# A decoder kernel: key bias by VectorE, a last pair without a next one, earlier evictions, split transposes

### Which function is being tuned?

```python
def front_layer_1(emb, latent):                 # softmax over the tokens, not over the context
    q = emb @ Wq + bq
    k = latent @ Wk + bk
    w = softmax((q @ k.T) / sqrt(256), axis=tokens)
    x = w @ (latent @ Wv + bv) + emb
    return layernorm(x, eps=1e-6) * gamma + beta

def decoder_step(t):                            # 6 layers, 16 heads of 64
    t = mha(ln(t), ln(t), self_mask) + t        # self-attention
    t = mha(src, ln(t), ctx_mask) + t           # cross-attention
    return t + relu(pre_ln(t) @ w1 + b1) @ w2 + b2
```

### What was edited?

- Middle front layer: the key bias times the queries is now made on 125 partitions at once (its weights are the bias column repeated 125 times, made by GpSimd), copied out by ScalarE, and added to the scores by VectorE, which also takes the maximum in the same instruction. The matmuls with ones are gone, and the exponential reads SBUF and no longer the bank.
- Last pair: everything that belongs to a next pair is left out on all engines, and the store of the output waits for the last residual alone.
- Decoder pairs: the first residual's banks are exchanged, and the order of values is 0, 1, 2, 3 where it was 0, 2, 1, 3; VectorE copies the first values out ahead of the second batch's norm.
- Decoder pairs: the evictions of the context sums (the value sums of the title) stand ahead of the row of their step, on ScalarE and VectorE.
- Decoder pairs: the sums of the next pair's first heads stand between the transposes of the two batches of the second norm.

```diff
-        fbk = [a[0:1, T2:2 * T2] for a in own]
+        fbk = [a[0:KR, T2:2 * T2] for a in own]
...
+            pool.wait_ge(front_q_loaded[1], 16 * FRONT_Q_DMAS)
+            pool.tensor_copy(bk_columns, fcol[:, 1, 1, :].unsqueeze(2).broadcast_to([P, EK, KR])).then_inc(bk_ready, 1)
...
                     if n == 1:
+                        pe.wait_ge(bk_ready, 1)
                         for e in range(EK):
-                            ins = pe.matmul(bank[0:1, T2:2 * T2], fcol[:, n, 1, e:e + 1], fqT[u][:, e, :],
+                            ins = pe.matmul(bank[0:KR, T2:2 * T2], bk_columns[:, e, :], fqT[u][:, e, :],
                                             start=e == 0, stop=e == EK - 1)
...
-                            if (k - NB) // (NU * NB) == 1:
-                                pe.wait_ge(exp_ready, at.at("exp", k - NB + 1))
-                            else:
-                                pe.wait_ge(negmax_ready, at.at("negmax", k - NB + 1))
+                            pe.wait_ge(negmax_ready, at.at("negmax", k - NB + 1))
...
-                                pe.matmul(o, ones, fbk[u][:, b * S:(b + 1) * S], start=True, stop=False)
-                                ins = pe.matmul(o, ctxT[:, ds(first + j * KR, KR)], query, start=False, stop=True)
+                                ins = pe.matmul(o, ctxT[:, ds(first + j * KR, KR)], query, start=True, stop=True)
...
-            def normed(at, n, name, a=tn):
+            def normed(at, n, name, a=tn, between=None):
...
                 for b in range(NB):
+                    if between and b == 1:
+                        between()
                     pe.wait_ge(tn_ready, at.at("tn", NB * n + b + 1))
...
-                    values(at, (0,))
+                    if not final:
...
+                        values(at, (0,))
...
-                    out_rows(at, [oT[:, c, :] for c in range(HC)], [w_o[:, c, :] for c in range(HC)], slots=OUT_SLOTS)
-                    values(at, (2, 1))
+                    out_rows(at, [oT[:, c, :] for c in range(HC)], [w_o[:, c, :] for c in range(HC)], slots=OUT_SLOTS[::-1])
+                    if not final:
+                        values(at, (1, 2))
...
-                        if t in KEY_STEPS:
+                        if t in KEY_STEPS and not final:
...
-                        if t in QUERY_STEPS:
+                        if t in QUERY_STEPS and not final:
...
-                    self_transposes(at, 0)
-                    self_transposes(at, 1)
-                    self_scores(at, 2)
-                    normed(at, 1, "proj0")
-                    self_sums(at, 0)
-                    self_transposes(at, 2)
-                    self_transposes(at, 3)
+                    if not final:
+                        self_transposes(at, 0)
+                        self_transposes(at, 1)
+                        self_scores(at, 2)
+                    normed(at, 1, "proj0", between=None if final else lambda: self_sums(at, 0))
+                    if not final:
+                        self_transposes(at, 2)
+                        self_transposes(at, 3)
...
                     out_rows(at, [hT[:, c, :] for c in range(FC)], [f_2[:, c, :] for c in range(FC)], written=1,
-                             slots=OUT_SLOTS, between=between)
-                    self_sums(at, 3)
+                             slots=OUT_SLOTS, between=None if final else between)
+                    if not final:
+                        self_sums(at, 3)
...
                     for t in range(NT + TURN_LAG):
+                        if t in TAKE_STEPS:
+                            contexts(TAKE_STEPS[t])
...
-                        if t in TAKE_STEPS:
-                            contexts(TAKE_STEPS[t])
...
-                            bank = filled(at, f"score{b}")
-                            link(at, dve.reduce_max(rtotal[0:KR, columns_of(m)],
-                                                    bank[0:KR, 0:KJ * S].rearrange("p (j s) -> p j s", j=KJ), AX.X))
-                            dve.tensor_scalar(negmax[0:KR, columns_of(m)], rtotal[0:KR, columns_of(m)], -FRONT_SCALE,
-                                              None, ALU.mult).then_inc(negmax_ready, 1)
+                            k = at.next(f"score{b}")
+                            gate(ready[f"score{b}"], at.at(f"score{b}", k + 1))
+                            for j in range(KJ):
+                                keys_of, col = slice(j * S, (j + 1) * S), NU * NB + KJ * m + j
+                                ins = dve.tensor_tensor_reduce(out=fprob[m][0:KR, keys_of], in0=banks[f"score{b}"][0:KR, keys_of],
+                                                               in1=fbk[u][:, b * S:(b + 1) * S], scale=-FRONT_SCALE,
+                                                               scalar=3.4e38, op0=ALU.add, op1=ALU.min,
+                                                               accum_out=negmax[0:KR, col:col + 1])
+                            ins.then_inc(negmax_ready, 1)
...
-                    residual(tw)
+                    residual(tw, slots=("proj1", "sum1"))
+                    if not final:
+                        values(at, 0)
                     normed(at, tw, batches=(1,))
-                    values(at, 0)
-                    values(at, 1)
-                    new_smask(it + 1)
+                    if not final:
+                        values(at, 1)
+                        new_smask(it + 1)
```

More of the change, by code:

```diff
@@ L79, in attention_layers @@
              "tr1": 3 * NU, "sum0": 3 * NU + 3 * NU // 2, "sum1": 3 + 3 * NU + 3 * NU // 2, "stats": NU, "tn": NU, "resid": 2 * NU, "negmax": 3 * NB * NU,
-             "exp": 3 * NB * NU, "prob": 3 * NB * NU, "rtotal": 0, "turned": 0, "dve": (4 * NB + 1) * NU, "pool": 2 * NU + 1, "high": 0, "tn_high": 0, "norm": 0}
+             "exp": 3 * NB * NU, "prob": 3 * NB * NU, "rtotal": 0, "turned": 0, "dve": (3 * NB + 1) * NU, "pool": 2 * NU + 1, "high": 0, "tn_high": 0, "norm": 0}
     SELF_MASKED = -1.0e30
@@ L496, in _ @@
                 rounds = rounds_in(it)
-                sp.wait_ge(smask_used, it + 1)
-                load_pair_smask(next_p)
+                if it < LAST:
+                    sp.wait_ge(smask_used, it + 1)
+                    load_pair_smask(next_p)
                 if new_layer:
@@ L512, in _ @@
                     load_raw(r + 1)
-                sp.wait_ge(ready["proj1"], at.at("proj1", 1 + V2 + QC_FILLS + HC // 2))
+                sp.wait_ge(ready["proj1"], at.at("proj1", 1 if it == LAST else 1 + V2 + QC_FILLS + HC // 2))
                 load_ff(l)
-                if it == L * PAIRS - 1:
+                if it == LAST:
                     break
@@ L660, in _ @@
                         load_parts(it + 2, "sa_v", "w_v")
-                    for g in range(3):
-                        normalise_group(at, g)
+                    if it < LAST:
+                        for g in range(3):
+                            normalise_group(at, g)
                     inverse_deviation(at)
-                    normalise_group(at, 3)
+                    if it < LAST:
+                        normalise_group(at, 3)
                     inverse_deviation(at)
@@ L668, in _ @@
                     add_bias(o_bias[:, 2, :])
+                    if it == LAST:
+                        break
                     for g in range(4, 7):
@@ L1065, in _ @@
                                         done(ins, name)
-                        if t == SCORE_0:
+                        if t == SCORE_0 and not final:
                             for i in range(2):
@@ L1149, in front_keyed @@
                     if n == 1:
-                        ins = copy(fbk[u], bank[0:1, T2:2 * T2])
+                        ins = copy(fbk[u], bank[0:KR, T2:2 * T2])
                     else:
@@ L1160, in front_softmax @@
                         else:
-                            bank = banks[f"score{b}"]
                             act.wait_ge(negmax_ready, at.at("negmax", k + 1))
@@ L1165, in front_softmax @@
                                 col = NU * NB + KJ * m + j
-                                ins = act.activation(fprob[m][0:KR, j * S:(j + 1) * S], bank[0:KR, j * S:(j + 1) * S],
-                                                     ACT.Exp, bias=negmax[0:KR, col:col + 1], scale=FRONT_SCALE,
+                                ins = act.activation(fprob[m][0:KR, j * S:(j + 1) * S], fprob[m][0:KR, j * S:(j + 1) * S],
+                                                     ACT.Exp, bias=negmax[0:KR, col:col + 1], scale=-1.0,
                                                      accum_out=total[0:KR, col:col + 1])
@@ L1292, in upper_part @@
                         name = QC_SETS[c // 2 % 2][c % 2]
-                        act.wait_ge(ready[name], at.at(name, QC[name] + c // 4 + 1))
+                        act.wait_ge(ready[name], at.at(name, (QC_LAST if final else QC)[name] + c // 4 + 1))
                         first = c // 2 * G + c % 2
@@ L1312, in _ @@
```

(59 more changed lines are left out.)

64 lines of the change are left out of this document (39 added, 25 removed).

### Where does the old version spend its time?

One profiled execution on the slowest core, in us unless ns is written; L12 is line 12 of the kernel. 1 busy time (PEld: TensorE's weight loads), 2 busy tenths in 40 slices (PEclk: granted clock), 3 DMA queues, 4 the chain that ended last, 5 costly groups with the idle time before them and its releaser, 6 DMA issues.

```text
span 2871.6 us, 65198 instructions
## 1 busy us (share of the span) xinstructions
PE 2786.0 (97%) x24622; PEld 2335.6 (81%) x24622; DVE 1706.2 (59%) x6403; ACT 1298.2 (45%) x4277; POOL 1179.7 (41%) x1466
## 2 busy tenths in 40 slices
PE   8989999999999999999999999999999999999999
PEld 6767788888888888888888888888888887888887
DVE  2356566566566565565665665665665665665665
ACT  2234454454454444444444544544544544544544
POOL 2314444344444334344344453444454433333333
PEclk9799999999999999999999999999999999999999
DMA  6233434326335236244336334335333344243230
GB/s 210 103 110 133 139 101 143 110 92 200 103 119 161 79 116 197 71 150 141 88 107 206 88 133 156 93 107 187 100 140 124 102 123 134 89 117 88 89 117 15
DMA packets 179310, 350.36 MB, mean 122 GB/s; under 512 B 18541, under 2 KB 143030, under 8 KB 169654
## 3 DMA queue, kind: packets, MB, share of 16 engines
q1 hardware_dynamic: 168630, 195.18, 23.8%
q0 software_dynamic: 10368, 151.00, 14.4%
HBM read 307.48 MB, written 38.67 MB: 121 GB/s over the span
## 4 chain that ended last, share of the span: by engine, by line
PE 82%; DVE 7%; POOL 7%; issue 3%; ACT 1%; DMA 0%; DVEq 0%; POOLq 0%; SPq 0%; ACTq 0%
PE proj L702 19%; PE sum L1061 16%; PE score L702 13%; PE proj L722 7%; PE sum L702 6%; PE sum L722 5%; PE proj L1082 3%; PE sum L938 3%; PE score L914 3%; POOL rstd L605 2%; PE proj L1019 2%; PE tr L1019 1%; PE tr L925 1%; POOL stage_parts L573 1%; PE tr L1061 1%
## 5 line engine op out<-in xcount | busy, mean ns | idle before, releaser
L656 POOL TENSOR_TENSOR prob<-prob,rtotal 128x375 f32<-128x375 f32 x672 | 544.1, 812 | 606.5 <-DVE rtotal L1686 605.5
L1136 ACT ACTIVATE prob<-prob,negmax 128x375 f32<-128x375 f32 (+1 forms) x686 | 417.9, 609 | 425.2 <-DVE negmax L1677 407.1
L1061 PE MATMUL sum<-pT,ctx 32*128 32x224 f32 (+1 forms) x4608 | 500.6, 358 | 15.0 <-DVE qcT L1669 15.0
L1061 PE MATMUL tr<-pT,ctx 32*128 32x224 f32 (+1 forms) x4608 | 500.6, 358 | 0.0
L1061 PEld LDWEIGHTS sum<-pT,ctx 32*128 32x128 f32 (+1 forms) x4608 | 417.9, 185 | 68.3 <-issue 62.8
L1677 DVE CUSTOM_DVE_ANT_0 prob<-score,cbias 128x375 f32<-128x375 f32 x672 | 357.0, 531 | 183.7 <-PE score L702 179.4
L1061 PEld LDWEIGHTS tr<-pT,ctx 32*128 32x128 f32 (+1 forms) x4608 | 417.0, 185 | 0.0
L1695 DVE STREAM_TRANSPOSE pT<-prob 128x384 f32<-128x384 f32 x672 | 373.1, 558 | 0.0
L702 PE MATMUL score<-ctx_parts,qc_high 128*128 128x376 f32 x1344 | 368.1, 355 | 0.0
L612 POOL TENSOR_TENSOR prob<-prob,rtotal 112x448 f32<-112x448 f32 x200 | 186.3, 931 | 435.2 <-DVE rtotal L1547 435.2
L1229 ACT ACTIVATE prob<-prob,negmax 112x112 f32<-112x112 f32 x800 | 298.9, 376 | 90.1 <-DVE negmax L1565 90.1
(11 more groups left out here) (309 smaller groups left out, 5307.0 us busy)
## 6 DMA issues: line engine op xcount, KB each, us to landing
w_vq_parts<-sa_v_parts POOLq DMA_DIRECT2D x24, 2048.0 KB, 8.9
w_kf_parts<-sa_k_parts POOLq DMA_DIRECT2D x24, 2048.0 KB, 8.6
w_vq_parts<-sa_q_parts POOLq DMA_DIRECT2D x24, 2048.0 KB, 9.1
w_kf<-ff_w SPq DMA_DIRECT2D x48, 1024.0 KB, 7.0
ctx<-ctx SPq DMA_DIRECT2D x192, 176.0 KB
stage<-sa_kv SPq DMA_DIRECT2D x24, 512.0 KB, 3.8
sa_v_parts<-stage_parts SPq DMA_DIRECT2D x12, 1024.0 KB, 5.2
sa_q_parts<-stage_parts SPq DMA_DIRECT2D x12, 1024.0 KB, 4.8
```

Of the source, the lines that this page charges most:

```text
L656: pool.tensor_tensor(row, row, rtotal[:, G * SG + i:G * SG + i + 1].broadcast_to([P, S2]), ALU.mult).then_inc(prob_ready, 1)
L1061: ins = pe.matmul(bank[:, 0:HT * R], ctx4[keys_of, m // (HALVES // NB), j, :], pT[keys_of, m % 2, :, j * R:(j + 1) * R], start=j == 0, sto ...
L1136: act.activation(o, i, ACT.Exp, bias=negmax[0:rows, col:col + 1], scale=scale, accum_out=total[0:rows, col:col + 1]).then_inc(exp_ready, 1)
```

### How long did it take before?

| what | before |
|---|---|
| median of three runs | 2871.41 us |
| profiled execution, its own time | 2873.49 us |
| its span | 2871.6 us |
| TensorE busy (PE) | 2786.0 us, 97% |
| VectorE (DVE) | 1706.2 us, 59% |
| ScalarE (ACT) | 1298.2 us, 45% |
| GpSimd (POOL) | 1179.7 us, 41% |
| chain that ended last | PE 82%, DVE 7%, POOL 7%, issue 3%, ACT 1% |
| granted TensorE clock, mean | 0.989 |

### What was predicted before the run?

TensorE was taken to bound the kernel nearly everywhere. About 30 us from waits, 11 from the middle front layer and 15 from the last pair sum to 56, less 3 for reappearing waits: 2818 us, between 2802 and 2838.

### Faster or slower?

Run time went down by 1.7%.

The changed kernel takes 2822.86 us (median of 4 runs, 2821.77 to 2825.08) against 2871.28 us before (4 runs, 2870.78 to 2872.62): 48.4 us less, a ratio of 0.9832 with a 95% interval of 0.9815 to 0.9849. The profiled execution has a span of 2823.3 us; TensorE is busy for 2736.2 us (97%), and its mean granted clock is 0.987.

What follows compares the result with a forecast made beforehand.

Steps and rivals of the forecast that it cites:

- Three waits in every pair: TensorE's addressed waits in 24 decoder pairs: transposes of the second norm, context sums and last values, together about 30 us back.
- early evictions of the context sums: Decoder pairs: context sums wait 15.0 us for VectorE to empty a bank; emptying it before the row maximum returns 13 us.
- the new order of the values: Decoder pairs: the last values wait 6.6 us for a copy; 6 us were counted back.
- the split transposes: Second norm: transposes wait 19.5 us; sums between batches cover the second batch's wait, later eviction takes some: 11 us back.
- The bias matmuls of the front: Middle front layer: bias matmuls leave TensorE's chain, 12.6 us; VectorE's additions stay shorter than TensorE's part; about 11 us remain.
- The last pair: Dropped work: about 24 us on the path plus some 4 us of transposes; softmax and norm latency shows, so 15 us off.
- The strongest way to a slower end: Moved evictions delay row maxima; TensorE waits 2.5 us longer per pair beyond all savings, about 2880 us; chance of slower 0.01.

### Why the total came out as forecast, and some of its terms did not

The change saves 48.4 us of 2871.3 because TensorE, busy for 97% of the span, gets through each of 23 pairs 1.39 us sooner with less waiting (32 us), gets through the middle front layer sooner (6 us of the 20 that it gains there reach the decoder), and has less to do in the last pair (10 us). The forecast was 2818 us, between 2802 and 2838; the kernel takes 2822.9. Put back one at a time, the five parts cost 46.6 us together, so that hardly anything is left unexplained; but the parts were sized less well than the sum.

**Three waits in every pair, forecast at 30 us together: right in sum, not in parts.** Undone one at a time, the early evictions of the context sums are worth 15.9 us (13 were forecast), the new order of the values 10.7 (6 were forecast) and the split transposes 3.7 (11 were forecast). That these add up to 30.3 is luck: two terms were too small and one too large. The forecast for the split had named the effect that would take from it, the later eviction by ScalarE, and sized it too small. Per pair 0.65 us of waiting for the second batch went away, but 0.45 us of waiting for ScalarE's normed tokens came in front of the feed-forward, because the sums put between the transposes take 0.92 us, more than the wait that they cover. A shorter piece of work in that place, the 0.55 us of one group's transposes, left 0.26 us of waiting and no wait for ScalarE, but gained only about 1 us in time, which the scatter hides. The order of the values brought more than its listed wait of 0.40 us per pair, because that row understates what the wait costs: from the start of the transposes to that of the products behind them 0.94 us passed before and 0.31 us after. With the old order put back it was 0.95 us again.

**The bias matmuls of the front, forecast at 11 us: the step that failed is that what TensorE gains there reaches the end.** TensorE finished that layer 19.7 us earlier, far more than the 12.6 us of the bias matmuls alone. Then it waited 11.7 us for the tokens that VectorE norms, and VectorE for GpSimd, which had the inverse deviations of the layer's norm queued behind six rounds of splitting weights. So 6.2 us reached the decoder by the trace (9.0 us by the median of the kernel with this part undone). With the deviations moved in front of the last two rounds the kernel took 2810.3 us, 12.6 us less than the changed one, and the decoder started 20.2 us earlier than before the change. The same move in the kernel before brought no clear gain (ratio 0.9993, interval 0.9983 to 1.0002). So the limit was no wait of TensorE before the change. But the trace of before has it: GpSimd ended its six rounds at 113.2 us and had only 3.94 us to spare until the first statistics came at 117.2 us, so that a gain of more than that had to run into it.

The gain of TensorE in that layer was larger than forecast for two reasons. The score matmuls themselves became cheaper: alternating with the bias matmuls they took 0.40 us each at the full clock, alone 0.22, so that a pair of 0.80 us became one of 0.22, 13.9 us for 24. And the clock held. The stretch with the bias matmuls, each of one row, ran at a granted clock of 0.61 on average while the profile shows the engine busy in all of its 32 us; without them it was 1.00 to the end of the scores and fell only when TensorE then waited 4.3 us. With every score matmul issued twice and the new order on GpSimd, so that there were as many as with the bias matmuls but all of 128 rows, the clock was 1.00 throughout. So it was not the number of matmuls. Whether it is the single row, or that each matmul takes 0.40 us beside it and not 0.22, the runs leave open. The Trainium skill, page "TensorE: Matmul & The Clock Gate", section "Part 1: The HAM clock gate", says that "the default state is throttled, and activity releases the throttle". Here an engine that was busy throughout, as the profile counts it, was throttled to 0.61 of full speed on average, so a busy share in the profile did not go with the full clock; the measurement decides.

**The last pair, forecast at 15 us: the step that failed is the size of what the freed engine loses.** By the trace the last pair is 10.2 us shorter, of which 1.4 us are what every pair gains; 8.8 us are what it no longer makes, and 7.3 us by the median with the last pair made whole again. Two things took more than was allowed for. First the clock, which the forecast did not price: TensorE now idled 2.54 and 1.15 us around the first norm's transposes and 2.54 and 1.21 us around the second's, the granted clock fell to 0.50, and the products behind took 4.95 and 9.15 us where they had taken 3.03 and 6.5, 4.5 us more (1.92 + 2.62). With products that nobody reads in those waits the clock stayed at 1.00, and the last pair took 95.3 us and not 99.7. With the clock held 13.2 us came off, of the 15 that were forecast, so the clock is most of the miss. Here the trace agrees with the same page and section of the Trainium skill, which give the lower clock to an idle engine. Second, the softmax stage: sixteen projections of 0.66 us and a score set of 0.97, 11.5 us of TensorE's work, were taken out of it, but the stage got only 6.1 us shorter (43.6 after 49.7), since VectorE's maxima and transposes pace its first twelve rows. With half of each row transposed in the last pair the stage lost just 1.3 us, nearly all of it in those rows (10.5 us after 11.6), so that VectorE is the limit in its beginning and not in all of it.

**The strongest way to a slower end, evictions that hold up the row maxima, did not come about.** The stage of scores and sums got 0.66 us shorter in a steady pair, and with the evictions put back alone the kernel took 15.9 us more.

### What carries over to other kernels?

A wait row is worth its whole length only where nothing else becomes ready later through the cure: the work put into a wait must be shorter than the wait, or the next consumer pays. It can also be worth more than its length, since the profile counts the wait from a modelled end: compare the starts of the instructions around it, before and after (0.63 us here, where 0.40 were listed). When a change brings the bounding engine earlier to a point, look up in the trace before when the other engines' queues reach that same point, even if they wait there now; the length of their wait is the room that there is. Where leftover work is cut from a pipeline's last round, price also the clock that the engine loses when it idles; a few products that nobody reads, sized to the wait, gave 4.4 us back.

### What did the runs show of the hardware?

- In 32 us in which the profile shows TensorE busy without a gap and its score matmuls alternate with matmuls of a single row, it was granted 0.61 of its clock (0.68 and 0.55 in the same 32 us of two other kernels with these matmuls); with as many score matmuls, all of 128 rows, it was granted 1.00.
- Two waits of 2.54 and 1.15 us with 0.43 us of transposes between them were followed by 16 products that took 4.95 us and not 3.03, with a granted clock of 0.50 from 2732 to 2734 us; with products in these waits it was 1.00.
- Matmuls of 128 rows and 112 columns took 0.40 us each at the full clock when they alternated with matmuls of one row (0.40 us too), and 0.22 us each one behind the other.
